# Loading weights and clearing tiles inside each pass's own block, with the biases split once on GpSimd

### What is the reference?

```python
x = _layernorm(x + _L0_attn_ref(x, Wq, Wk, Wv))                       # A1: attention, no biases
x = _layernorm(x + _L0_xattn_ref(x, ctx, ctx, wq, bq, wk, bk, ...))   # A2: cross attention
x = _layernorm(x + _L0_ffn_ref(x, w_gate, w_up, w_down))              # quantized MLP
x = _layernorm(x + _L1_attn_ref(x, qkv_w, qkv_b, proj_w, proj_b))     # A3: attention with rotary
x = _layernorm(x + _L1_xattn_ref(ctx, x))                             # distances, DTW, path
x = _layernorm(x + _L1_ffn_ref(x, Wq, bq, Wk, bk, ...))               # A4: attention with gates
```

### What was edited?

The `fixed` block is gone. Each pass's block issues stream 0's loads, then the weights and bias rows, then the loads of streams 1 to 3; the engines wait for the weights at their first use. The clears stand at the head of VectorE's part of the same block. The bf16 splits of all three biases have tiles that last over all passes; GpSimd makes them once in pass A, whose block also loads their rows.

```diff
-        weights_loaded, bias_split = sem("weights_loaded"), sem("bias_split")
+        weights_loaded = {p: sem(f"weights_loaded_{p}") for p in PASSES}
+        rows_loaded, bias_split, shifts_cleared = sem("rows_loaded"), sem("bias_split"), sem("shifts_cleared")
...
+        split = {n: sb(n + "_split", [P, D], BF16) for n in SPLIT_BIASES}
...
-                walk(sp, lambda ck, step: do(ck, step) if step[0] in ("load", "fetch", "store") else None)
+                def fetch_weights():
+                    for n, t in w.items():
+                        sp.dma_start(t[:].rearrange("p a b -> p (a b)"), io[n]).then_inc(weights_loaded[phase], 16)
+                    for n, t in row.items():
+                        sp.dma_start(t[:], io[n][None, :].partition_broadcast(P).rearrange("p o d -> p (o d)")).then_inc(
+                            weights_loaded[phase], 16)
+                    if phase == "A":
+                        for n, t in tiles.bias_row.items():
+                            sp.dma_start(t[:], io[n][None, :].partition_broadcast(P).rearrange("p o d -> p (o d)")).then_inc(
+                                rows_loaded, 16)
+
+                ck = Clock(sp)
+                for n, step in enumerate(line):
+                    ck.move(n)
+                    if n == 1:
+                        fetch_weights()
+                    if step[0] in ("load", "fetch", "store"):
+                        do(ck, step)
...
+                    if ck.turn == 0 and kind in ("q", "k"):      # TensorE
+                        pe.wait_ge(weights_loaded[phase], loads_due)
...
+                if phase == "A":                                 # GpSimd
+                    pool.wait_ge(rows_loaded, 16 * len(SPLIT_BIASES))
...
+                    for n, out3 in split.items():
+                        high, low, rest = (tiles.split_part[i][:] for i in range(3))
+                        link_split(pool.tensor_copy(high, tiles.bias_row[n][:]))
+                        link_split(pool.tensor_tensor(rest, tiles.bias_row[n][:], high, ALU.subtract))
+                        link_split(pool.tensor_scalar(out3[:], high, ident[:, 0:1], None, ALU.mult))
+                        for i in (1, 2):
+                            link_split(pool.tensor_copy(low, rest))
+                            link_split(pool.tensor_tensor(rest, rest, low, ALU.subtract))
+                            link_split(pool.tensor_scalar(low, low, ident[:, i:i + 1], None, ALU.mult))
+                            link_split(pool.tensor_tensor(out3[:], out3[:], low, ALU.add))
...
+                        if ck.turn == 0:                         # VectorE, q and k of A3, q of A4; v of all
+                            dve.wait_ge(weights_loaded[phase], loads_due)
...
+                for s in range(STREAMS[phase]):                  # VectorE, ahead of its steps
+                    dve.memset(vv[s][:, :, :, HD:HD + 1], 1.0)
+                    dve.memset(vv[s][:, :, :, HD + 1:VW], 0.0)
+                    dve.memset(mp[s][:], 0.0).then_inc(shifts_cleared, 1)
+                dve.wait_ge(shifts_cleared, sum(STREAMS[p] for p in PASSES if p <= phase))
                 walk(dve, do)
...
-                with nc.Block() as fixed:
-                    @fixed.sync
-                    def _(sp):
...
-                        for dst, src in loads:
-                            sp.dma_start(dst, src).then_inc(weights_loaded, 16)
-                        weights[0] += 16 * len(loads)
-                        sp.wait_ge(weights_loaded, weights[0])
-
-                    @fixed.vector
-                    def _(dve):
...
-                        for s in range(STREAMS[phase]):
-                            dve.memset(tiles.mp[s][:], 0.0)
-                            dve.memset(tiles.vv[s][:, :, :, HD:HD + 1], 1.0)
-                            dve.memset(tiles.vv[s][:, :, :, HD + 1:VW], 0.0)
-                        if tiles.split:
-                            dve.wait_ge(weights_loaded, weights[0])
-                        for n, out3 in tiles.split.items():
...
```

More of the change, by code:

```diff
@@ L483, in __init__ @@
                 self.w = {n: sb(n, [P, FC, D], F32, where) for n in io["square_weights"] if n.startswith(att)}
-                self.row = {n: sb(n, [P, D], F32, where) for n in ALL_BIASES if n.startswith(att)}
-                self.split = {n: sb(n + "_split", [P, D], BF16, where) for n in SPLIT_BIASES if n.startswith(att)}
-                self.split_part = [sb(f"{phase}split{i}", [P, D], BF16 if i < 2 else F32, where) for i in range(3)] if self.split else []
+                self.row = {n: sb(n, [P, D], F32, where) for n in ALL_BIASES if n.startswith(att) and n not in SPLIT_BIASES}
                 keys, nt = KEYS[att], tiles_of(att)
@@ L499, in __init__ @@
                 self.pr = [[sb(f"{phase}pr{i}_{g}", [P, QT, S], F32, where) for g in range(4)] for i in range(GROUPS)]
+                self.loads = 16 * (len(self.w) + len(self.row))
                 if phase == "A":
+                    self.bias_row = {n: sb(n + "_row", [P, D], F32, where) for n in SPLIT_BIASES}
+                    self.split_part = [sb(f"split{i}", [P, D], BF16 if i < 2 else F32, where) for i in range(3)]
                     self.x0T, self.outT, self.at = each("x0T", [P, FC, S]), each("outT", [P, H // 4, S]), each("at", [P, QT, D])
@@ L534, in segment @@
             counts = Counts(line)
-            att, w, row, split = PASSES[phase][0], tiles.w, tiles.row, tiles.split
+            att, w, row, loads_due = PASSES[phase][0], tiles.w, tiles.row, tiles.loads
             x0, x, vv, kb, qb, mp, outT = tiles.x0, tiles.x, tiles.vv, tiles.kb, tiles.qb, tiles.mp, tiles.outT
@@ L982, in link, with link_split @@
                     ck.link(ins, "pool_step")
+                if phase == "A":
+                    pool.wait_ge(rows_loaded, 16 * len(SPLIT_BIASES))
+                    splits = [0]
+                    def link_split(ins):
+                        ins.then_inc(bias_split, 1)
+                        splits[0] += 1
+                        pool.wait_ge(bias_split, splits[0])
+                    for n, out3 in split.items():
[8 more added lines that the diff above has]
+                            link_split(pool.tensor_tensor(out3[:], out3[:], low, ALU.add))
                 def do(ck, step):
@@ L1006, in do @@
                     elif kind == "norm" and att != "A1" and step[3] == 0:
+                        if ck.turn == 0:
+                            pool.wait_ge(weights_loaded[phase], loads_due)
                         bias = row[att + "_bo"][:].unsqueeze(1).to_broadcast([P, QT, D])
@@ L1247, in build @@
         base["bank"] = [0] * BANKS
[L1249 to L1255, removed]
         def run(phase):
@@ L1262, in run @@
                 tiles = Tiles(phase, where)
-                with nc.Block() as fixed:
-                    @fixed.sync
-                    def _(sp):
-                        loads = [(t[:].rearrange("p a b -> p (a b)"), io[n]) for n, t in tiles.w.items()]
-                        loads += [(t[:], io[n][None, :].partition_broadcast(P).rearrange("p o d -> p (o d)"))
-                                  for n, t in tiles.row.items()]
-                        for dst, src in loads:
-                            sp.dma_start(dst, src).then_inc(weights_loaded, 16)
-                        weights[0] += 16 * len(loads)
-                        sp.wait_ge(weights_loaded, weights[0])
-                    @fixed.vector
-                    def _(dve):
-                        for s in range(STREAMS[phase]):
-                            dve.memset(tiles.mp[s][:], 0.0)
-                            dve.memset(tiles.vv[s][:, :, :, HD:HD + 1], 1.0)
-                            dve.memset(tiles.vv[s][:, :, :, HD + 1:VW], 0.0)
-                        if tiles.split:
-                            dve.wait_ge(weights_loaded, weights[0])
-                        for n, out3 in tiles.split.items():
[L1284 to L1292, removed]
                 counts = Counts(line)
```

### Where does the old version spend its time?

One profiled execution on the slowest core, in us unless ns is written; L12 is line 12 of the kernel. 1 busy time (PEld: TensorE's weight loads), 2 busy tenths in 40 slices (PEclk: granted clock), 3 DMA queues, 4 the chain that ended last, 5 costly groups with the idle time before them and its releaser, 6 DMA issues. The chain is left out here.

```text
span 6721.6 us, 142690 instructions
## 1 busy us (share of the span) xinstructions
PE 5683.2 (85%) x54804; PEld 3882.5 (58%) x54914; DVE 5399.0 (80%) x12498; ACT 3825.4 (57%) x7089; POOL 2562.5 (38%) x2572
## 2 busy tenths in 40 slices
PE   6999999687878878886899999999139888988988
PEld 4666666454545455553676677766126666666665
DVE  6878888588888888888787887888668888888887
ACT  5777777455555555553566666666325555555554
POOL 0122111122222222222354445444126666666665
PEclk9999999788888898987999999999569999999998
DMA  1111111100000000000011001100100000000000
GB/s 58 43 44 44 46 44 41 36 20 22 23 21 25 21 21 25 21 20 24 26 33 32 30 25 34 31 30 28 36 22 23 23 25 27 21 27 23 23 23 18
DMA packets 140390, 194.38 MB, mean 29 GB/s; under 512 B 25808, under 2 KB 63696, under 8 KB 139344
## 3 DMA queue, kind: packets, MB, share of 16 engines
q1 hardware_dynamic: 139728, 185.26, 8.7%
HBM read 113.03 MB, written 72.18 MB: 28 GB/s over the span
## 5 line engine op out<-in xcount | busy, mean ns | idle before, releaser
L1085 DVE TENSOR_REDUCE Amp<-pj 128x2 f32<-128x512 f32 x1024 | 644.6, 683 | 118.2 <-PE pj L800 118.2
L1085 DVE TENSOR_REDUCE Dmp<-pj 128x2 f32<-128x512 f32 x1024 | 641.1, 684 | 88.4 <-PE pj L800 86.4
L1085 DVE TENSOR_REDUCE Cmp<-pj 128x2 f32<-128x512 f32 x1024 | 642.8, 685 | 82.1 <-PE pj L800 80.9
L938 ACT ACTIVATE Dpr<-st 128x512 f32<-128x512 f32 x1024 | 529.2, 606 | 312.8 <-PE st L735 311.7
L938 ACT ACTIVATE Apr<-st 128x512 f32<-128x512 f32 x1024 | 528.6, 603 | 274.3 <-PE st L735 272.6
L938 ACT ACTIVATE Cpr<-st 128x512 f32<-128x512 f32 x1024 | 528.7, 603 | 174.6 <-PE st L735 172.6
L1020 POOL TENSOR_SCALAR Bve<-Bmv 128x2 f32<-128x2 f32 x128 | 29.1, 227 | 1339.4 <-DVE Bmv L1152 1339.4
L996 POOL TENSOR_TENSOR Dnrm<-Dnrm,power 128x32 f32<-128x32 f32 x64 | 348.8, 5449 | 196.5 <-DVE Dnrm L1063 196.5
L1020 POOL TENSOR_SCALAR Ave<-Amv 128x2 f32<-128x2 f32 x64 | 14.6, 228 | 1020.2 <-DVE Amv L1152 1020.2
L938 ACT ACTIVATE Bpr<-st 77x512 f32<-77x512 f32 x512 | 261.5, 592 | 191.7 <-PE st L735 191.0
L735 PE MATMUL st<-Aq,Ak 32*128 32x256 f32 x4096 | 330.4, 397 | 5.6 <-DVE Aq L1092 4.7
(11 more groups left out here) (310 smaller groups left out, 15553.9 us busy)
## 6 DMA issues: line engine op xcount, KB each, us to landing
Ax0T<-in_xT SPq DMA_DIRECT2D x64, 256.0 KB, 2.8
Ax<-in_x SPq DMA_DIRECT2D x64, 256.0 KB, 3.4
x_A_scratch<-Ax SPq DMA_DIRECT2D x64, 256.0 KB, 2.0
Bx<-x_A_scratch SPq DMA_DIRECT2D x64, 256.0 KB, 2.9
x_B_scratch<-Bx SPq DMA_DIRECT2D x64, 256.0 KB, 2.0
Cx<-x_B_scratch SPq DMA_DIRECT2D x64, 256.0 KB, 2.9
x_C_scratch<-Cx SPq DMA_DIRECT2D x64, 256.0 KB, 2.0
Dx<-x_C_scratch SPq DMA_DIRECT2D x64, 256.0 KB
```

The lines of the kernel that those rows point to most:

```text
L938: ck.tell(act.activation(dst, st[bank][0:n, :], ACT.Exp, scale=HD ** -0.5), "probs_ready", step)
L1085: ins = dve.tensor_reduce(dst, src, AX.X, ALU.max, negate=True)
```

### How long did it take before?

| | |
|---|---|
| time, median of 3 runs | 6720.48 us (6718.82 to 6723.12) |
| the profiled execution's own time | 6723.68 us |
| its span | 6721.6 us |
| mean granted TensorE clock | 0.926 |
| PE busy | 5683.2 us (85%) |
| DVE busy | 5399.0 us (80%) |
| ACT busy | 3825.4 us (57%) |
| POOL busy | 2562.5 us (38%) |

### Did it help?

New time over old: 0.9966, so close to no change.

The changed kernel takes 6700.21 us, median of six runs (6693.95 to 6704.93), against 6723.40 us (6718.82 to 6730.39) for six runs of the kernel before. The ratio is 0.9966, 95% interval 0.9953 to 0.9978: faster by 0.34%, with bounds of 0.22% and 0.47%. By medians that is 23.2 us where 29.4 were forecast (by the interval, 14.8 to 31.6), and 6700.2 lies just above the range given.

A forecast was written before the change was run, and what follows sets the result against it. Passes bound by TensorE, VectorE and their waits; only the four starts, where TensorE idles, shorten: 2.7 (A) + 12.9 (B) + 4.3 (C) + 9.5 (D) = 29.4 us, so 6720.5 - 29.4 = 6691 us, range 6682 to 6699.

The forecast's parts named there:

- The order of work in B and D, and what it waits for: Starts of B and D: first projection waits for stream 3's tokens behind 14 loads (6.6 us), first path for stream 1.
- The time to land: At the pass starts: 3.1 us after issue for B's last tokens, 2.9 to 3.8 for D's; A's weights near 39.5.
- Little should be lost behind the starts: Rest of each pass: little of the 29.4 us lost, as every queue starts earlier by the same step, order fixed.
- The rival, that less idle time lowers the granted clock: Less idle at starts: mean clock falls 0.926 to 0.920, TensorE work grows some 37 us, about 6728; given little chance.
- GpSimd's split counts nothing: Pass A: GpSimd's 33 small operations take perhaps 25 to 35 us while it idles until 115.60; counted as nothing.

### Why the prediction came out right in its direction and too large in its size

The main cause, shown by the traces of the kernel before, of the changed one and of its variants: the kernel is faster because TensorE and VectorE stand idle for a shorter time at the starts of the four passes. From a pass's first transfer to the first work that waits for one, the kernel before took 63.1 us in sum and the changed one 39.4; the 23.7 us between them agree with the measured 23.2 (14.8 to 31.6). Variants of the changed kernel follow the same sum, within intervals of 6 to 10 us to either side. With the separate block for weights and clears put back the starts are 15.4 us shorter than before and the time, by its ratio, 14.8 less; with the split on VectorE in the pass's own block 18.8 and 19.5; with the bias rows moved behind all stream loads 30.6 and 33.

**The order of work in B and D, and what it waits for: right.** The prediction said that B's first projection goes on waiting for stream 3's tokens and D's first path for stream 1's inputs, each behind one row of transfers. The traces show these releasers, and the fixed order of B does begin with stream 3 and that of D with stream 1. The issue of B's 14 transfers was put at 6.6 us and took 6.5; that of D's 15 up to stream 1's tokens at 6.4, and took 6.5.

**The time to land: the step that failed.** The prediction took landing times from the kernel before, where weights and streams went out separately, and used them in a queue nearly twice as full (14 transfers in a row in B where 8 stood before). It said 3.1 us for B's last tokens, 2.9 to 3.8 for D's, 5.0 for C's last bias row, and A's weights at 39.5. Measured from the end of the issue they took 4.8, 5.4 and 6.1 us, and A began at 40.5. Every start so came out longer: gains of 1.8 (A), 11.4 (B), 3.0 (C) and 7.5 us (D) where 2.7, 12.9, 4.3 and 9.5 were forecast, 5.7 us less in sum, nearly all of the 6.2 us that the gain fell short. Where the bias rows were moved behind the streams, with the same bytes, C's start fell from 10.4 to 6.2 us and D's from 11.9 to 8.9. Part of that is an earlier issue of what is waited for, and C's first projection no longer waits for rows at all; but D's tokens, waited for in both, landed 3.7 us after the end of their issue in place of 5.4. So the order of the transfers has a share in the landing. What else has one stays open: B's tokens took 4.6 us to land even with no row ahead of them. The views of the transfer engines over B's start fit this. These are the lines of the changed kernel, 40 slices of 1259 to 1271 us, busy share in tenths and rate:

```profile
DMA  0000669679999979999999997999999986421000
GB/s 0 0 0 0 144 174 246 143 307 362 389 287 246 307 273 362 376 389 386 314 178 186 171 133 198 318 273 344 368 389 402 396 314 235 165 102 41 0 0 0
```

And this is the busy share in the kernel before, from the first weight load on, 40 slices of 1262 to 1277 us:

```profile
DMA  0059699999688998996400000000000000000000
```

In the changed kernel the engines are at nine tenths for most of the 10 us in which they move the 2.68 MB of B's start, and a transfer has to share them with those around it. Before, no transfer ran for some 9 us between the weights and the stream loads. The dip to 133 to 198 GB/s in the middle lies just ahead of the landing of the two bias rows (1266.4 and 1267.8). The Trainium skill (DMA: Bandwidth & Descriptors, Bandwidth) gives a core about 358 GB/s while its neighbour on the same memory streams too, and has up to 425 measured for a core alone, below a ceiling of 435 for the fabric. This kernel runs on one core, and the trace agrees with the figures for a core alone: five slices of 0.3 us in a row have 344 to 402 GB/s, 380 in the mean.

**"Little should be lost behind the starts": right as far as these profiles can tell.** The bodies sum to 6623.9 and 6622.8 us in two profiles of the kernel before, and to 6629.0, 6623.5, 6626.7 and 6624.6 in the changed one and the three variants. One pass's body alone varies by as much: B's showed 1901.4 us in one profile of the kernel before and 1907.1 in the next, and 1907.1 to 1908.8 in the four others. A loss of 2 or 3 us couldn't be told from that. Who compares only the two first traces sees 18.5 us instead of 23 and would look for a loss in B that the change doesn't cause.

**The rival, that less idle time lowers the granted clock: its size is refuted, a small part of it isn't excluded.** The rival wanted a mean clock of 0.920 and a time near 6728. The mean over the runs was 0.9255 for 15 runs of the kernel before and 0.9253 for six of the changed one, and 0.9263, 0.9273 and 0.9260 with the block back, the split on VectorE and the rows last; this doesn't order the kernels by their idle time. But the starts of B, C and D stand at 0.50 and became 21.9 us shorter, which alone would lift the mean by 0.0014 with the rest unchanged. So outside the starts the changed kernel had some 0.0016 less. Among runs of one and the same kernel the time goes with this mean: the unchanged kernel took 6716.5 us at 0.927 and 6731.9 at 0.924, the one with the block back 6700.8 at 0.930 and 6720.8 at 0.924, so 3 to 5 us for each 0.001. By an estimate from these, 0.0016 would be 5 to 8 us. Whether the change causes it or the few runs happened to get it isn't shown; the variant with the split on VectorE has a start almost as short and none of it.

**GpSimd's split counts nothing: right.** It ran from 43.1 to 67.8 us, 24.6 us, just under the 25 to 35 estimated, far ahead of GpSimd's first step in pass A (114.1). A's body was 1214.3 to 1219.8 us in the three profiles without GpSimd's split and 1215.2 to 1218.7 in the three with it.

**The range.** 6682 to 6699 held an error of 8 to 9 us to either side. The optimistic landing times all err the same way and took 5.7 us of it. Another 2.9 us are the base: the prediction started from 6720.5, the median of three runs, and over six it was 6723.4. Together with a spread of 11 us between runs of the changed kernel that was enough to leave the range by 1.2 us; with the first base the same gain would have stayed inside.

### What carries over to other kernels?

When two groups of transfers are joined into one queue, keep the issue times but not the landing times: read those from a stretch that is as full, or add up bytes and slow patterns ahead of the transfer that is waited for. Issue first what the first work waits for, and put broadcast rows last. B works on stream 3 first and D on stream 1, yet both load stream 0 first; no run put the stream that is needed first at the head of the queue. Compare passes start by start and body by body, with a second profile of the unchanged kernel, before a few microseconds of a body are explained.

### What did the runs show of the hardware?

Bias rows, 1 KB each spread to 128 partitions and counted as 128 KB, move at a lower rate than matrices of 256 KB. The windows of the kernel before in pass C's first block show it, the first while the matrices land, the second mostly while the last rows do, and the third is this second window in the other profile of the same kernel; the last three columns are granted clock, busy share of the engines and GB/s:

```profile
3187.50:3190.50 3.00, 0.00 (x0) 0.00 (x0) 2.80 (x9) 0.00 (x0) 0.00 (x0) 0.50 0.89 302
3190.50:3194.50 4.00, 0.00 (x0) 0.00 (x0) 0.06 (x1) 0.00 (x0) 0.00 (x0) 0.50 0.67 145
3192.50:3196.50 4.00, 0.00 (x0) 0.00 (x0) 0.23 (x1) 0.00 (x0) 0.00 (x0) 0.50 0.49 156
```

The rate halves in both profiles, to 145 and 156 GB/s. Whether the engines also work longer for each byte isn't shown: in the first profile the busy share falls by a quarter only (302 / 0.89 = 339 GB/s with all engines busy against 145 / 0.67 = 216), in the second it falls as the rate does (156 / 0.49 = 318). That the repeated read of one row is the reason was not tried.

The issue of one transfer by SyncE, 0.43 us as a rule, took 1.92 us at B's start with the rows last (the first matrix), and 1.61 at B's start in the second profile of the unchanged kernel. What held them isn't shown.

On bf16 with a scalar per partition, GpSimd's multiply of 128x256 took 0.92 to 0.94 us, against 0.67 for its sum of two tensors and 0.29 for VectorE's same multiply.

The time of an execution goes with the mean clock that it is granted: of the 15 runs of the unchanged kernel the six up to 6723.2 us had 0.926 or 0.927, the nine above had 0.924 or 0.925.
